# Transposes of layer-norm tiles, q and k moved from TensorE to transposing DMAs

## What was changed

16 q, 16 k, 16 second q, 14 of the 16 layer-norm tiles of attention and 24 of the 32 of the feed-forward networks are now turned by DMAs with a transpose, issued on SyncE's queue in the same or in neighbouring slots; they write SBUF directly. The transposes on TensorE, the copies on ScalarE and the PSUM waits that belonged to them go. The first q lands in the place in QKT where the second will, instead of in a tile of its own. Some slots move.

```diff
-AT = {'at': (108, 114, 16, 33), 'qkv': (110, 116, 21, 39), 'qt': (117, 124, 30, 48), 'kt': (118, 125, 32, 48), 'q2': (125, 137, 48, 69)}
-MAX0 = (119, 122, 126, 128, 130, 132)
+AT = {'at': (108, 114, 16, 33), 'qkv': (110, 116, 21, 39), 'qt': (117, 123, 28, 46), 'kt': (117, 123, 28, 46), 'q2': (125, 135, 45, 69)}
+MAX0 = (120, 122, 126, 128, 130, 132)
 MAXB = (38, 41, 50, 56, 59, 66)
 FIRST_FTP = (99, 102, 104, 109, 152, 152, 161, 161)
-FTP_LATER, ROUTE_LATER = (22, 24)
+FTP_LATER, ROUTE_LATER = (22, 25)
 ROUTE_FIRST = (3, 11, 112, 162)
-ROUTE = [...] + [FTP[-1] + 2]
+ROUTE = [...] + [FTP[-1] + 4]
...
 def pe_max(eng, n, s):
-    eng.wait_ge(*L['a_qc'].at(t, 'q'))
-    eng.wait_ge(*L['a_kc'].at(t, 'k'))
+    q_turned(eng, t)
+    k_turned(eng, t)
...
-        mm = eng.matmul(..., QT1[rows(h), 2 * kv + q % 2, :], keys[rows(h), 0, kv, :], ...)
+        mm = eng.matmul(..., qk[rows(h), t % 2, 2 * kv + q % 2, :], keys[rows(h), 0, kv, :], ...)
...
 def pe_scores(eng, i, s):
-    eng.wait_ge(*L['a_q2'].at(2 * b + 1, 'q'))
+    q2_turned(eng, 2 * b)
+    q2_turned(eng, 2 * b + 1)
...
 # pe_slot: the calls of pe_qtp, pe_ktp and pe_qtp2 go
-    for t in due(ATP, s):
+    for t in due(ATP[:2], s):
         pe_atp(eng, t, s)
-    for f in due(FTP, s):
+    for f in due(FTP[:2 * BT], s):
         pe_ftp(eng, f, s)
...
 # act_slot: the calls of act_q2, act_qc, act_kc and act_fc of the tiles from 8 on go
...
+def sp_ftp(eng, f):
+    r, c = divmod(f, BT)
+    eng.wait_ge(*L['p_gu'].at(4 * END[(r - 2) // NB, (r - 2) % NB] + 3, 'u'))
+    eng.wait_ge(*L['p_lg'].at(r - 2, 'lg'))
+    eng.wait_ge(*L['a_fx'].at(f, 'xh'))
+    eng.wait_ge(*L['g_fl'].at(f, 'xl'))
+    eng.dma_start(XS16[:, r % 2, :, :, c, :].rearrange('p h k q -> p (h k) q'), flat(xf_of(f), 'hw'), transpose=True).then_inc(s_ft[f % 2], 16)
+
+def sp_atp(eng, t):
+    eng.wait_ge(*L['p_qk'].at(t - 1, 'qkv'))
+    eng.wait_ge(*L['a_ax'].at(t, 'xh'))
+    eng.wait_ge(*L['g_al'].at(t, 'xl'))
+    eng.dma_start(XTA[:, :, :, :].rearrange('p h k q -> p (h k) q'), flat(XA16[:, :, :], 'hw'), transpose=True).then_inc(s_at, 16)
+
+def sp_qt(eng, t):
+    qkt_freed(eng, t)
+    eng.wait_ge(*L['v_ql'].at(t, 'qlo'))
+    eng.wait_ge(*L['g_qz'].at(t, 'z'))
+    eng.dma_start(QKT[:, t // 2 % 2, t % 2, 0:H // 2, :], flat(QS[:, t % 2, :, :, :], 'hsc'), transpose=True).then_inc(s_qt[t % 2], 16)
+
+def sp_kt(eng, t):
+    qkt_freed(eng, t)
+    eng.wait_ge(*L['v_ql'].at(t, 'klo'))
+    eng.dma_start(QKT[:, t // 2 % 2, t % 2, H // 2:, :], flat(KS[:, :, :, :, :], 'husc'), transpose=True).then_inc(s_kt, 16)
+
+def sp_q2(eng, t):
+    eng.wait_ge(*L['v_mm'].at(t, 'm2'))
+    eng.dma_start(QKT[:, t // 2 % 2, t % 2, 0:H // 2, :], flat(QS[:, t % 2, :, :, :], 'hsc'), transpose=True).then_inc(s_q2[t % 2], 16)
+
 def sp_slot(eng, s):
+    for t in due(QTP2, s):
+        sp_q2(eng, t)
+    for t in due(ATP[2:], s):
+        sp_atp(eng, t + 2)
+    for t in due(QTP, s):
+        sp_qt(eng, t)
+    for t in due(KTP, s):
+        sp_kt(eng, t)
+    for f in due(FTP[2 * BT:], s):
+        sp_ftp(eng, f + 2 * BT)
```

More of the change, by code:

```diff
@@ L101 @@
 TILE = [s - 4 - (f % 2 == 0 and f >= 3 * BT) for f, s in enumerate(FTP)]
-ROUTE = list(ROUTE_FIRST) + [FIRST + BATCH * (2 * b + 2) + ROUTE_LATER for b in range(NB - 1)] + [FTP[-1] + 2]
+ROUTE = list(ROUTE_FIRST) + [FIRST + BATCH * (2 * b + 2) + ROUTE_LATER for b in range(NB - 1)] + [FTP[-1] + 4]
 def due(bases, s, off=0):
@@ L198, in build @@
         KS = sb('KS', [P, KVH, 2, 4, HD], F16)
-        QT1 = sb('QT1', [P, H // 2, P], F16)
         VR = sb('VR', [P, 2, KVH, HD], F32)
@@ L215, in build @@
         s_i1, s_i2, s_ag, s_st = (sem('s_i1'), sem('s_i2'), sem('s_ag'), sem('s_st'))
+        s_ft, s_at = ([sem(f's_ft{i}') for i in range(2)], sem('s_at'))
+        s_qt, s_q2 = ([sem(f's_{c}{i}') for i in range(2)] for c in ('qt', 'q2'))
+        s_kt = sem('s_kt')
         N_AW = 8
@@ L241, in xf_freed, with turned_by_dma, xs_turned, xa_turned @@
         def xf_freed(eng, f):
-            g = f - (BT if f < 2 * BT else 2)
-            if g >= (2 * BT if f >= 2 * BT else 0):
-                eng.wait_ge(*L['p_ft'].at(g, 'tp'))
+            if f < 2 * BT:
+                if f >= BT:
+                    eng.wait_ge(*L['p_ft'].at(f - BT, 'tp'))
+            elif f >= 2 * BT + 2:
+                turned_by_dma(eng, f - 2)
+        def turned_by_dma(eng, f):
+            eng.wait_ge(s_ft[f % 2], 16 * ((f - 2 * BT) // 2 + 1))
+        def xs_turned(eng, r):
+            if r < 2:
+                eng.wait_ge(*L['a_fc'].at(BT * r + BT - 1, 'xs'))
+            else:
+                for c in (BT - 2, BT - 1):
+                    turned_by_dma(eng, BT * r + c)
+        def xa_turned(eng, t):
+            if t >= 2:
+                eng.wait_ge(s_at, 16 * (t - 1))
+        def q_turned(eng, t):
+            if t >= 0:
+                eng.wait_ge(s_qt[t % 2], 16 * (t // 2 + 1))
+        def k_turned(eng, t):
+            if t >= 0:
+                eng.wait_ge(s_kt, 16 * (t + 1))
+        def q2_turned(eng, t):
+            if t >= 0:
+                eng.wait_ge(s_q2[t % 2], 16 * (t // 2 + 1))
         def logits(r):
@@ L250, in turned @@
         def turned(f):
-            if f < 2 * BT:
-                return (S0, S2)[f % 2][:, 0:D]
-            return S0[:, 0:D] if f < 3 * BT else S2[:, f % 2 * D:(f % 2 + 1) * D]
+            return (S0, S2)[f % 2][:, 0:D]
         def s0_read(eng, s):
@@ L260, in s0_read @@
             eng.wait_ge(*L['v_mp'].at(before(MAXS, s), 'a'))
-            eng.wait_ge(*L['a_q2'].at(before(QTP2, s), 'q'))
-            f = max((f for f in range(3 * BT) if (f % 2 == 0 or f >= 2 * BT) and FTP[f] < s), default=-1)
+            f = max((f for f in range(0, 2 * BT, 2) if FTP[f] < s), default=-1)
             eng.wait_ge(*L['a_fc'].at(f, 'xs'))
@@ L269, in s1_read @@
             eng.wait_ge(*L['v_mp'].at(before(MAXS, s), 'b'))
-            eng.wait_ge(*L['a_ac'].at(before(ATP, s), 'xt'))
-            odd = before(QTP[1::2], s)
-            eng.wait_ge(*L['a_qc'].at(2 * odd + 1 if odd >= 0 else -1, 'q'))
+            eng.wait_ge(*L['a_ac'].at(before(ATP[:2], s), 'xt'))
             pv_read(eng, s, (2,))
@@ L283, in s2_read @@
             eng.wait_ge(*L['v_qb'].at(before(QKVP, s), 'qb'))
-            even = before(QTP[0::2], s)
-            eng.wait_ge(*L['a_qc'].at(2 * even if even >= 0 else -1, 'q'))
-            eng.wait_ge(*L['a_kc'].at(before(KTP, s), 'k'))
             eng.wait_ge(*L['v_op'].at(before(OUTP, s), 'ad'))
-            f = max((f for f in range(NT + NT) if (f % 2 == 1 if f < 2 * BT else f >= 3 * BT) and FTP[f] < s), default=-1)
+            f = max((f for f in range(1, 2 * BT, 2) if FTP[f] < s), default=-1)
             eng.wait_ge(*L['a_fc'].at(f, 'xs'))
@@ L302, in pe_gu @@
             if m == 0 and BEGIN[a, b] == j:
-                eng.wait_ge(*L['a_fc'].at(BT * (a * NB + b) + BT - 1, 'xs'))
+                xs_turned(eng, a * NB + b)
             eng.wait_ge(*L['v_h'].at(k - 2, 'h'))
@@ L358, in pe_lg @@
                 eng.wait_ge(*L['g_rw'].at(0, 'b3'))
-            eng.wait_ge(*L['a_fc'].at(BT * r + BT - 1, 'xs'))
+            xs_turned(eng, r)
             for c in range(BT):
@@ L365, in pe_ftp @@
         def pe_ftp(eng, f, s):
[L366 to L371, removed]
+            (s2_read if f % 2 else s0_read)(eng, s)
+            eng.wait_ge(*L['a_fc'].at(f - 2, 'xs'))
             if f == 0:
@@ L392, in pe_qkv @@
                 eng.wait_ge(*L['v_wq'].at(0, 'lo'))
-            eng.wait_ge(*L['a_ac'].at(t, 'xt'))
+            if t < 2:
+                eng.wait_ge(*L['a_ac'].at(t, 'xt'))
+            xa_turned(eng, t)
             q = 0
@@ L399, in pe_qkv @@
             mm.then_inc(L['p_qk'].sem, 1)
[L401 to L418, removed]
         def pe_max(eng, n, s):
@@ L428, in pe_max @@
             keys = QKT[:, t // 2 % 2, :, H // 2:, :]
+            qk = QKT[:, t // 2 % 2, :, :, :]
             rows = lambda h: slice(64 * h, 64 * h + 64)
@@ L434, in pe_max @@
                     for h, bank in ((0, S0), (1, S1)):
-                        mm = eng.matmul(bank[:, q * P:(q + 1) * P], QT1[rows(h), 2 * kv + q % 2, :], keys[rows(h), 0, kv, :], start=q == 0, stop=q == 3, skip_group_check=True, tile_position=(64 * h, 0))
+                        mm = eng.matmul(bank[:, q * P:(q + 1) * P], qk[rows(h), t % 2, 2 * kv + q % 2, :], keys[rows(h), 0, kv, :], start=q == 0, stop=q == 3, skip_group_check=True, tile_position=(64 * h, 0))
                         if q == 3:
@@ L440, in pe_max @@
                     for h, bank in ((0, S0), (1, S1)):
-                        mm = eng.matmul(bank[:, q * 2 * P:(q + 1) * 2 * P], QT1[rows(h), 2 * j + q, :], keys[rows(h), :, j, :], start=q == 0, stop=q == 1, skip_group_check=True, tile_position=(64 * h, 0))
```

(41 more changed lines are left out.)

## The program it belongs to

```python
x = x + 0.5 * ffn(layernorm(x))
x = x + attn(layernorm(x))
x = x + 0.5 * ffn(layernorm(x))
# ffn: 8 experts of inner width 512, all computed for all tokens
#   probs = softmax(h @ router_w.T); w = the probs kept by top-p 0.9
#   out += ((silu(h @ gate[e].T) * (h @ up[e].T)) @ down[e].T) * w[:, e:e+1]
# attn: 16 heads of 16, 4 key/value heads; q and k are RMS-normed, rotated, q times a gain;
#   causal softmax(q k.T / 4) @ v, then the output projection
```

## Baseline

| | |
|---|---|
| time, median of 3 | 1164.2 us (1164.08 to 1164.38) |
| span of the profiled execution | 1162.9 us |
| TensorE matmul busy | 1140.2 us, 98% |
| VectorE busy | 804.0 us, 69% |
| GpSimd busy | 668.5 us, 57% |
| ScalarE busy | 575.3 us, 49% |
| DMA | 19.25 MB, mean 17 GB/s |
| granted TensorE clock | 9 tenths or more in all 40 slices |

### Profiler output for the unedited kernel

The page is one execution under the profiler, slowest core; times in us unless marked ns, Lnnn a source line. Parts: engine busy times, 40 slices in busy tenths (PEclk is TensorE's granted clock), DMA queues, the critical chain, the costliest instruction groups (busy, mean ns, idle before and its releaser), DMA issues.

```text
span 1162.9 us, 23008 instructions
## 1 busy us (share of the span) xinstructions
PE 1140.2 (98%) x8161; PEld 688.5 (59%) x8161; DVE 804.0 (69%) x1993; ACT 575.3 (49%) x954; POOL 668.5 (57%) x737
## 2 busy tenths in 40 slices
PE   5899999999999999999999999999999999999998
PEld 2466555665565665665665666665656666656565
DVE  7878887678788677677677777767767455554443
ACT  4545544444555655555555555555455554333332
POOL 4545444368387677668667668658656464332322
PEclk9999999999999999999999999999999999999999
DMA  5411210000000000000000000000000000000000
GB/s 182 130 56 55 73 51 1 1 1 2 1 1 2 1 2 2 1 1 1 2 1 1 1 1 2 10 10 1 1 2 5 15 2 1 1 19 1 1 1 19
DMA packets 10109, 19.25 MB, mean 17 GB/s; under 512 B 2192, under 2 KB 6800, under 8 KB 10000
## 3 DMA queue, kind: packets, MB, share of 16 engines
q1 hardware_dynamic: 10000, 17.80, 4.7%
HBM read 15.70 MB, written 2.10 MB: 15 GB/s over the span
## 4 chain that ended last, share of the span: by engine, by line
PE 89%; DVE 0%; issue 0%; DVEq 0%
PE YB L330 27%; PE G L311 26%; PE U L311 26%; PE S L490 2%; PE S L467 2%; PE S L397 1%; PE S L505 1%; PE S L441 1%; PE S L407 1%; PE S L449 1%; PE S L378 0%; PE S L435 0%; PE S L499 0%; PE S L386 0%; PE S L417 0%; PE S L330 0%
## 5 line engine op out<-in xcount | busy, mean ns | idle before, releaser
L1103 POOL TENSOR_TENSOR HS<-TS,HS 128x512 f16<-128x512 f32 x256 | 300.4, 1173 | 396.6 <-ACT HS L564 395.6
L311 PE MATMUL G<-XS,W 128*128 128x512 f16 x1536 | 376.3, 381 | 0.9 <-ACT XS L594 0.9
L330 PE MATMUL YB<-W,HS 128*128 128x256 f16 x3036 | 373.8, 273 | 3.3 <-DVE X L748 2.6
L311 PE MATMUL U<-XS,W 128*128 128x512 f16 x1536 | 375.0, 380 | 0.8 <-DVE W L833 0.8
L727 DVE SCALAR_TENSOR_TENSOR TS<-TS,G 128x512 f32<-128x512 f32 x256 | 175.2, 684 | 241.9 <-ACT TS L557 241.7
L330 PEld LDWEIGHTS YB<-W,HS 128*128 128x128 f16 x3036 | 289.9, 98 | 75.1 <-DVE X L748 5.9
L564 ACT ACTIVATE HS<-TS 128x512 f16<-128x512 f32 x256 | 161.0, 629 | 250.9 <-DVE TS L732 250.5
L557 ACT ACTIVATE TS<-G,TSC 128x512 f32<-128x512 f32 x256 | 175.5, 686 | 209.9 <-PE G L311 202.7
L311 PEld LDWEIGHTS U<-XS,W 128*128 128x128 f16 x1536 | 150.7, 98 | 183.8 <-issue 2.7
L311 PEld LDWEIGHTS G<-XS,W 128*128 128x128 f16 x1536 | 146.6, 98 | 134.8 <-issue 2.9
L732 DVE SCALAR_TENSOR_TENSOR TS<-TS,U 128x512 f32<-128x512 f32 x256 | 176.0, 687 | 29.6 <-DVE TS L727 2.3
(11 more groups left out here) (178 smaller groups left out, 840.4 us busy)
## 6 DMA issues: line engine op xcount, KB each, us to landing
room<-in_gate SPq DMA_DIRECT2D x4, 512.0 KB, 3.2
room<-in_up SPq DMA_DIRECT2D x4, 512.0 KB, 3.3
room<-in_down SPq DMA_DIRECT2D x4, 512.0 KB, 3.9
QKT<-in_gate SPq DMA_DIRECT2D x4, 512.0 KB, 3.8
QKT<-in_up SPq DMA_DIRECT2D x4, 512.0 KB, 3.4
QKT<-in_down SPq DMA_DIRECT2D x4, 512.0 KB, 4.1
out_y<-X SPq DMA_DIRECT2D x16, 128.0 KB, 1.7
X<-in_x SPq DMA_DIRECT2D x3, 512.0 KB, 5.8
```

The lines of the kernel that those rows point to most:

```text
L311: mm = eng.matmul(bank[:, :], W[:, e, wl, jj, kk * I + m * P:kk * I + (m + 1) * P], flat(XS16[:, b % 2, xl, kk, :, :], 'cq'), start=q == 0 ...
L330: mm = eng.matmul(out, HS[:, j % 2, hl, kk, m * P:(m + 1) * P], W[:, e, wl, 2, kk * D:(kk + 1) * D], start=kk + hl + wl == 0, stop=kk == K ...
L1103: eng.tensor_tensor(HS[:, j % 2, 1, m, :], TS[:, k % 3, :], HS[:, j % 2, 0, m, :], ALU.subtract).then_inc(L['g_lo'].sem, 1)
```

## Forecast, written ahead of the run

TensorE's stream, busy for 98% of the span, was taken as the bound. Savings of 17.9 us (q, k, second q) and 8.7 us (layer-norm tiles) gave 1137.6 us; with 3 us of waits the forecast was 1141 us, between 1135 and 1168.

## Timing with the edit

The edit saved 1.7% of the run time.

The changed kernel takes 1144.11 us (1143.84 to 1144.43) against 1164.29 us before: 20.2 us less, a ratio of 0.9825 with a 95% interval of 0.9813 to 0.9838. The span of the profiled execution goes from 1162.9 to 1142.2 us.

A forecast was written before the change was run, and what follows sets the result against it.

The forecast's parts named there:

- The price of a transpose: TensorE's stream: eight transposes hold it 0.45 us (first q 0.44), four 0.23 us; removing them all saves 26.6 us.
- The waits that remain: First tiles and where the fourth block's logits follow one slot behind their transposes: a few one-time waits, 3 us together.
- The latency of the DMAs: Slots 45 and 46, ahead of slot 50's maxima: 640 KB at the store's pace take 8.5 us, fitting in 11.4 us.
- The strongest way to the other side: Transposing DMAs at half the store's pace: TensorE waits 5.6 us in each of seven batches, about 1177 us; slower given 0.21.

## Afterwards

### Why the prediction was right

The prediction was 1141 us, in a range of 1135 to 1168, and 1144.1 us was measured. The main cause is that TensorE bounds this kernel and 472 transposes left its stream. With all transposing DMAs kept and the same number of idle transposes put back on TensorE, without ScalarE's copies, the kernel took 1165.9 us: the whole gain is TensorE's time, and none of it ScalarE's.

**The price of a transpose** was read from the starts of neighbouring groups, 0.45 us for eight, 26.6 us in all. That holds: 0.45/8 = 56 ns, and the account closes with it to 0.7 us, but for the last line. The table counts 56 ns for each transpose removed, adds the 1.05 us that TensorE waited in slot 117 before the change, and takes off the waits (over 0.1 us) of each kernel's TensorE timeline from slot 117 to the end of the last unit but the tail, which all share. "Alone" means that only these are turned by DMAs.

| kernel | transposes, us | waits, us | account, us | span shorter by, us |
|---|---|---|---|---|
| changed kernel | 26.4 | 6.1 | 21.4 | 20.7 |
| layer-norm tiles alone | 8.5 | 3.4 | 6.2 | 6.0 |
| q, k, second q alone | 17.9 | 2.2 | 16.7 | 16.9 |
| changed kernel, routers at slot 24 | 26.4 | 2.9 | 24.6 | 23.9 |
| changed kernel, all slots of before | 26.4 | 3.7 | 23.8 | 22.0 |

The last line is 1.8 us short: behind its wait of 2.51 us for k the granted clock was 0.50, and three groups took 1.7 us more. The Trainium skill ("TensorE: Matmul & The Clock Gate", "Wait — 56ns, not 53.3ns?") gives 55.6 ns from start to start for 128 columns at 2.4 GHz; the trace agrees, with 0.45 us for eight at a granted clock of 9 tenths or more.

**The waits that remain** were put at 3 us, at the first tiles and one router, for the latency of the DMAs. This term was mis-sized and of another kind: 6.1 us, of which 3.5 us are TensorE waiting for VectorE to free the one bank of the down products, and 2.6 us for GpSimd's low half of the hidden values; no wait for a transposing DMA. Less the 1.05 us of waiting that went, which the prediction did not count, it is 5.1 us. Half of it came from one number of the change. The later routers moved from slot 24 to 25, where three of VectorE's operations for them run beside GpSimd's and took 2.58 us in place of 0.80; with that number alone put back the kernel took 1141.1 us, 3.0 us less. With half the columns in VectorE's maxima, and all else as in the changed kernel, it took 1141.6 us. The rest of the waits sits mostly at the first tiles, and there it is GpSimd that is full: in the changed kernel TensorE waited 1.89 us for hidden values that GpSimd could not begin on before it had spent 3.55 us on the norms of the next q and k, and with half the maxima the wait was still 1.70 us. Two attempts to move work there, both with those routers put back, were no faster than that alone: 1144.3 us with the third block's router two slots earlier, 1141.9 us with the first maxima one slot earlier.

**The latency of the DMAs** was taken from a plain store of 128 KB, 1.7 us, and the tightest place was sought in slots 45 to 50, with 8.5 us of transfers in 11.4 us. The conclusion held, for another reason. A transposing DMA occupies SyncE's queue for 1.2 us and lands 2.3 to 2.8 us after its issue in the median, at most 4.2 us; and the slots that SyncE's work is filed under are only an order, so those three do not start together (in one batch the second q goes out at 574.9, the first q at 579.6, k at 580.9 and lands at 584.8, and the maxima start at 590.2). With the slots of before, where a first q and k are filed two slots ahead of their maxima, no maxima but the first waited. The second q of the odd tiles lands 4.5 to 5.8 us before its scores. With twice as many transposing DMAs the kernel took 1145.3 us, no difference beyond the intervals.

**The strongest way to the other side**, DMAs at half the store's pace and 1177 us, was right in kind and did not apply, as q landed in 2.8 us. With every odd second q made some 8 us later the kernel took 1188.5 us, 24 us slower than before: eight waits of 3.5 us for the DMA, 28.4 us, and on top 18.2 us because the granted clock fell to 0.50 after each. A price by the length of the waits alone, as in the prediction, is too low.

### What to carry to other kernels

Where TensorE's stream has no gaps, price a transpose by the distance of the starts of the groups around it, and then ask which engine is next: here 6.1 us of waits came in against the 26.4 us that TensorE gave up, 3.5 us for VectorE and 2.6 us for GpSimd, and a slot more or less for VectorE's work on the routers was worth 3 us. A slot on a queue that waits for semaphores only is an order and not a time; what counts there is what stands ahead and when that becomes ready. Price a late DMA on TensorE's path by its wait and by the half clock behind it (28.4 and 18.2 us for eight waits here).

### What was not expected of the hardware

- In the windows read, these waits of TensorE were followed by a granted clock of 0.50 (1.2 GHz): 2.39 us with the third block's router two slots earlier, 2.51 us with all the slots of before, and each of the eight, 2.54 to 5.04 us, with the second q made late; after one of 3.17 us twelve down products took 2.59 us instead of 1.47. After 1.89 us in the changed kernel (270.3 to 272.2) and 2.17 us with the first maxima at slot 119 (270.4 to 272.6) the clock stayed at 1.00.
- The issue of a transposing DMA held SyncE's queue 1.19 to 1.23 us in the median (at most 2.2 us), and hardly longer for 256 KB than for 128 KB; landing took 2.8 us against 2.3 to 2.4.
- GpSimd took 3.55 us for a power of 128 x 20 elements, three times the 1.16 us of its subtraction of 128 x 512.
- In the changed kernel an operation of VectorE on 128 x 256 took 1.33 us while GpSimd worked on the hidden values (538.74 to 539.90), and with the routers one slot earlier, apart from such work, 0.42 us. The Trainium skill ("SBUF — State Buffer", "Terms") has it that VectorE and GpSimd share a pair of ports which one instruction holds to its end while the other waits. This row agrees: the operation started at 538.84 and ended 0.27 us after GpSimd's did. No run changed this overlap alone.
